# Cross-attention and expert layers on eight cores: the mean taken off after the transposes, values scaled as they leave PSUM, x of the second tile added in PSUM

## The chip, the cores and the metric

One Trainium2 chip, eight cores, one launch. Each core computes 256 of the 2048 tokens and shares nothing with the others; every core loads the same weights and context. The metric is device microseconds of the slowest core. A core has TensorE (PE, matmuls), VectorE (DVE), ScalarE (ACT), GpSimd (POOL) and SyncE (SP, here only DMA issue).

## The reference

```python
x = x + tanh(g_xattn) * xattn(layernorm(x), ctx)     # x 2048x256, ctx 1601x192
x = x + tanh(g_ffn) * ffn(layernorm(x))
# xattn: q = xn @ Wq + bq; k = ctx @ Wk + bk; v = ctx @ Wv + bv
#        softmax(q k^T / sqrt(32)) @ v @ Wo + bo      (one softmax over 1601 keys, over all 256 columns)
# ffn, two rounds: router, top 2 of 6 experts, softmax of the two gates;
#        each unit: h = x Wup + bup; a = silu(h Wg + bg) * h; a Wdown + bdown
#        two shared units beside the six experts; y = rmsnorm(x + z) * norm_w
```

## The kernel before, in words

All of it is straight-line code with semaphores, one instruction list for each engine, written out by hand. A core has two tiles (t = 0, 1) of 128 tokens. A precise fp32 operand is held as a high part (the tensor cast to fp32r) and a low part (the tensor minus its high part), and one product is three passes. High parts are mostly ACT's, low parts DVE's or POOL's. Matmuls on plain fp32 operands run as two records each in the trace.

**Front.** SP issues x, the attention weights in parts (query weights first, then key weights), the context transposed (`y_raw`, four blocks of 400 keys, each as a 128-row part and a 64-row part `YB`), the context by rows (`yn_raw`, three parts), and then the weights of the experts. DVE takes mean and variance of x (L674 to L679), POOL the root (L429). PE transposes x (L1022), ACT copies it to `xn_t` (L519). The query is computed from raw x: two matmuls give the column sums of the query weights (L1028), four give the raw query (L1036), two tiny transposes turn mean and standard deviation into a two-row operand (L1047, `moments_t` L521), and one two-row matmul for each half adds minus mean times sums and standard deviation times bias (L1041). The missing factor 1/std is folded into the scale of the softmax. The two halves leave PSUM by ACT (L523) and DVE (L700), and PE multiplies them with the key weights into three score operands A, E, B (L1058, `Z_ORDER`), so that keys themselves are never computed.

**Scores.** For each tile and block of keys, five passes (L1093). Context blocks are converted to fp32r first: POOL does the 128-row parts of blocks 0 and 1 (L436) and the 64-row part of block 1 (L439), ACT the 64-row part of block 0 and all of blocks 2 and 3 (L500, L505). DVE writes the low parts in a fixed order behind the query copy: block 0 (L691), its 64 rows (L696), block 1 (L691), then the low parts of the score operands (L704), then the rest, between them the maxima of the finished score banks (L720). Then come the maximum of the row (L725, L728), the exponentials of tile 0 on ACT (L541, L544), and its transposes on PE (L1114).

**Values.** ACT casts the three parts of `yn` (L509), POOL writes their low parts (L449), after DVE has finished all of the transposed context. Products of the probabilities with the context rows are L1127 (high) and L1131 (low), in four groups for each tile; the fourth group of tile 0 needs the third part of `yn`. The result leaves by two DVE instructions (`values`, L761 and L763), is transposed (L1141), and is multiplied by the product of value and output weights (`attention_out`). The sum of the probabilities stands in a spare column of `u32`, which carries the bias.

**Norm before the experts.** `residual(t)` (L774) scales the attention output by tanh over the sum and adds x, both in PSUM; L777 to L783 take the statistics; POOL's `ln_root` (L426) the root; `normed(t)` (L787) the result; PE transposes (L1161), ACT and DVE split (L587, L829). PE is kept occupied across waits by products of ones that nobody reads (`keep_warm`, L1013): 12 at the start, 3 between the value transposes of tile 1 and its output product, 19 behind that product. POOL writes the low parts of the experts' weights (L469) all along; the first `BEFORE_NORM` = 5 of 22 stand in its list in front of the two roots.

**Experts.** Two rounds of eight units, nearly all of it L993.

## Time and profile before

| | us |
|---|---|
| median of 3 runs (lowest, highest) | 117.83 (117.63, 118.06) |
| the profiled execution | 117.99 |
| span of its slowest core, core 2 | 116.2 |
| spans of all cores | 114.8 to 116.2 |

The span is the time from a core's first to its last instruction; the run's time is 1.8 us more. Starts in the views are microseconds from the span's start, and each core has its own. A bracket at the end of a row of the timeline tells how long the engine sat idle before it and what released it.

### The profile page before, as it was taken

The numbers are of one execution on the slowest core, as the hardware profiler recorded it, in microseconds if no ns is written. First come the engines' busy times: TensorE is split into PE (matmuls) and PEld (weight loads), VectorE is DVE, ScalarE is ACT, GpSimd is POOL, SyncE is SP. The second block draws the span as 40 slices with busy tenths as digits, with TensorE's granted clock in tenths as the row PEclk, the third lists the DMA queues.
The fourth block names the chain that finished last, engine by engine and source line by source line (L and its number), as shares of the span: only waits on it lengthen the run. The fifth ranks groups of instructions, "written<-read, shape, count | busy, mean of one in ns | idle before, by whom it ended". The sixth has DMA issues, their size and how long they took to land.

```text
span 116.2 us, 2326 instructions; the slowest of 8 cores (114.8 to 116.2 us)
## 1 busy us (share of the span) xinstructions
PE 109.4 (94%) x813; PEld 103.3 (89%) x813; DVE 83.8 (72%) x216; ACT 70.8 (61%) x158; POOL 47.3 (41%) x61
## 2 busy tenths in 40 slices
PE   5999999999999999999999999999999999999940
PEld 5556899899988999999999999969999999999930
DVE  0333999847778539969885889753896988588892
ACT  3304697996599767987766655323574754544530
POOL 7446209964098999997404307200000000000220
PEclk9999999999999999999999999999999999999999
DMA  2999989999999100000000000000000000000002
GB/s 74 219 248 238 317 273 265 241 262 310 291 343 323 49 3 0 0 0 6 0 0 0 6 0 0 0 3 0 6 0 0 0 0 6 3 0 0 0 0 90
DMA packets 7417, 10.38 MB, mean 89 GB/s; under 512 B 1111, under 2 KB 3822, under 8 KB 7406
## 3 DMA queue, kind: packets, MB, share of 16 engines
q1 hardware_dynamic: 7258, 10.23, 30.3%
q8 instruction: 6, 0.10, 0.4%
q14 instruction: 5, 0.04, 0.1%
q10 hardware_dynamic: 148, 0.02, 0.1%
HBM read 9.98 MB, written 0.26 MB: 88 GB/s over the span
## 4 chain that ended last, share of the span: by engine, by line
PE 72%; DVE 13%; ACT 4%; DMA 4%; issue 3%; POOLq 1%; SPq 0%; POOL 0%; ACTq 0%; DVEq 0%
PE ps L993 51%; PE ps L1127 4%; DMA wa<-w_att 4%; PE ps L1013 4%; PE ps L1114 3%; DVE yk L691 2%; PE ps L1131 2%; DVE yk L696 2%; DVE bmax L720 2%; PE ps L1036 2%; PE ps L1028 2%; PE ps L1070 1%; ACT prob L541 1%; ACT sg L609 1%; PE ps L1270 1%
## 5 line engine op out<-in xcount | busy, mean ns | idle before, releaser
L469 POOL TENSOR_TENSOR w_lo<-w_raw,w_hi 128x512 fp32r<-128x512 f32 x22 | 27.9, 1296 | 16.6 <-ACT w_hi L513 16.6
L838 DVE SCALAR_TENSOR_TENSOR h_lo<-ps,colp,h_hi 128x256 fp32r<-128x256 f32 x32 | 14.0, 478 | 9.0 <-ACT h_hi L601 8.9
L609 ACT ACTIVATE sg<-ps,colp 128x256 f32<-128x256 f32 x32 | 13.4, 471 | 7.2 <-PE ps L993 7.1
L601 ACT ACTIVATE h_hi<-ps,colp 128x256 fp32r<-128x256 f32 x32 | 13.4, 473 | 7.1 <-PE ps L993 6.7
L993 PE MATMUL ps<-h_hi,w_hi 128*128 128x256 f32 x64 | 16.9, 287 | 0.1
L993 PE MATMUL ps<-xT_hi,w_hi 128*128 128x256 f32 x64 | 17.0, 288 | 0.0
L993 PE MATMUL ps<-xT_hi,w_lo 128*128 128x256 f32 x64 | 16.7, 283 | 0.0
L993 PE MATMUL ps<-h_hi,w_lo 128*128 128x256 f32 x64 | 16.5, 280 | 0.0
L489 POOL TENSOR_TENSOR a_lo<-aa,a_hi 128x256 fp32r<-128x256 f32 x2 | 1.5, 740 | 33.5 <-ACT a_hi L620 33.4
L993 PE MATMUL ps<-w_hi,a_hi 128*128 128x256 f32 x56 | 14.5, 280 | 0.0
L993 PE MATMUL ps<-w_lo,a_hi 128*128 128x256 f32 x56 | 14.4, 280 | 0.0
L850 DVE SCALAR_TENSOR_TENSOR ps<-ps,colp,sg 128x256 f32<-128x256 f32 x24 | 10.6, 488 | 4.5 <-ACT sg L609 4.4
L993 PE MATMUL ps<-xT_lo,w_hi 128*128 128x256 f32 x64 | 12.9, 282 | 0.0
L513 ACT CAST w_hi<-w_raw 128x512 fp32r<-128x512 f32 x22 | 12.8, 623 | 0.0
L993 PE MATMUL ps<-h_lo,w_hi 128*128 128x256 f32 x64 | 12.7, 279 | 0.0
L993 PEld LDWEIGHTS ps<-h_hi,w_hi 128*128 128x128 f32 x64 | 12.1, 188 | 0.5 <-DVE a_lo L862 0.3
L993 PEld LDWEIGHTS ps<-xT_hi,w_lo 128*128 128x128 f32 x64 | 12.2, 190 | 0.0
L993 PEld LDWEIGHTS ps<-xT_hi,w_hi 128*128 128x128 f32 x64 | 12.2, 190 | 0.0
L993 PEld LDWEIGHTS ps<-h_hi,w_lo 128*128 128x128 f32 x64 | 12.1, 189 | 0.0
L626 ACT CAST a_hi<-ps 128x512 fp32r<-128x512 f32 x12 | 7.0, 587 | 7.3 <-DVE ps L850 7.3
L993 PE MATMUL ps<-w_hi,a_lo 128*128 128x256 f32 x56 | 11.2, 281 | 0.0
L993 PEld LDWEIGHTS ps<-w_lo,a_hi 128*128 128x128 f32 x56 | 10.6, 188 | 0.0
(157 smaller groups left out, 242.1 us busy)
## 6 DMA issues: line engine op xcount, KB each, us to landing
w_raw<-w_ffn SPq DMA_DIRECT2D x22, 256.0 KB, 9.2
wa<-w_att SPq DMA_DIRECT2D x3, 256.0 KB, 7.3
y_raw<-ctxT SPq DMA_DIRECT2D x3, 200.0 KB, 7.1
yn_raw<-ctx SPq DMA_DIRECT2D x1, 576.0 KB, 9.0
yn_raw<-ctx SPq DMA_DIRECT2D x1, 384.0 KB, 9.4
wa<-w_att SPq DMA_DIRECT2D x1, 320.0 KB, 6.9
y_raw<-ctxB SPq DMA_DIRECT2D x3, 100.0 KB, 7.1
yn_raw<-ctx SPq DMA_DIRECT2D x1, 288.0 KB, 8.8
```

Source lines behind the costliest of these rows:

```text
L469: nc.gpsimd.tensor_tensor(w_lo[s][:, mat(m)], w_raw[s][:, mat(m)], f(w_hi[s][:, mat(m)]), ALU.subtract).then_inc(w_split_lo[s], 1)
L513: nc.scalar.copy(w_hi[s][:, mat(m)], w_raw[s][:, mat(m)]).then_inc(w_split_hi[s], 1)
L601: nc.scalar.activation(h_hi[:, n % 2, c, :], ps[:, H_BANKS[n % 3], c * TOK:c * TOK + TOK], ACT.Identity, bias=colp[:, BU + C * k + c:BU + ...
L609: nc.scalar.activation(sg[:, n % 2, c, :], ps[:, G_BANKS[n % 2], c * TOK:c * TOK + TOK], ACT.Silu, bias=colp[:, BG + C * k + c:BG + C * k ...
L626: nc.scalar.copy(a_hi[:, m % 3], activations(r, k)).then_inc(a_act, C)
L691: nc.vector.tensor_tensor(yk[:, Y_LO, lo:hi], raw_block(b)[:, 0], f(yk[:, Y, lo:hi]), ALU.subtract).then_inc(y_lo, 1)
L838: nc.vector.scalar_tensor_tensor(out=h_lo[:, n % 2, c, :], in0=ps[:, H_BANKS[n % 3], c * TOK:c * TOK + TOK], scalar=colp[:, BU + C * k + c ...
L850: nc.vector.scalar_tensor_tensor(out=dst, in0=ps[:, H_BANKS[n % 3], c * TOK:c * TOK + TOK], scalar=colp[:, BU + C * k + c:BU + C * k + c + 1],
L993: last = nc.tensor.matmul(dst, left, right, start=(start and i == 0), stop=(stop and i == len(pairs) - 1))
L1013: nc.tensor.matmul(ps[:, bank, 0:WARM], warm_rows[:, 0:P], warm_rows[:], start=True, stop=True)
L1114: m = nc.tensor.transpose(ps[:, SCORE[t][i], n * P:n * P + P], prob[t][:, kb * P:kb * P + P], ident[:])
L1127: nc.tensor.matmul(ps[:, U_BANK[t], 0:2 * DC], pT_hi[t][:, kb * P:kb * P + P], yn[:, kb, :, :].rearrange("p h d -> p (h d)"), start=(kb == ...
```

## The change

- Query. The mean is spread along the partitions by two transposes of a repeated column (`across`) into PSUM; ACT's copy of the transposed x goes to `x_turned`, and DVE subtracts the mean (`xn_t`). The weight sums (L1028), the moments and their two-row matmuls (L1041) are gone. The standard deviation is spread the same way, copied to `std_rows` by ACT, and DVE adds it times the query bias (a column of `colp`) as each half of the query leaves PSUM. Both halves are now DVE's. The load of the bias rows is gone. PE has three fillers behind the mean, and one behind the query.
- POOL waits for the scale of the softmax before it clears three buffers. The 128-row part of context block 0 goes from POOL to ACT.
- The key product takes A, B, E in its first half. The first score passes alternate between the tiles.
- The third part of `yn` is cast by POOL in front of its low part, not by ACT in front of the exponentials.
- Values are multiplied by tanh over sum as they leave PSUM; the spare column holds tanh. x of tile 1 is added in PSUM by one fp32 matmul with the identity, x of tile 0 by a plain addition.
- Fillers: 1 in place of 3 in front of the output product of tile 1, and 12 in place of 19 behind it.
- Four weight lows stand in front of the norm's roots, not five.

Declarations, buffers and the host's list of inputs are left out of the diff.

```diff
@@ -73,7 +73,7 @@
 LATE_SETS = (5, 6)
 SPLIT_ORDER = [(0, 0), (1, 0), (0, 1), (1, 1), (1, 2), (2, 0), (3, 0), (2, 1), (0, 2), (4, 0), (3, 1), (1, 3),
                (5, 0), (4, 1), (2, 2), (6, 0), (5, 1), (3, 2), (6, 1), (4, 2), (5, 2), (6, 2)]
-BEFORE_NORM = 5
+BEFORE_NORM = 4
 
 BQ = 0
 BU = BQ + C
@@ -90,8 +90,8 @@
 TWO_HI, TWO_LO = 31, 96
 
 
-MOMENT_BANK, SUMS_BANK = 5, 4
-LN_BANKS, Q_BANKS, Z_BANKS, VO_BANK = (0, 3), (1, 2), (0, 3, 1), 6
+MEAN_BANK, STD_BANK = 5, 4
+LN_BANKS, Q_BANKS, Z_BANKS, VO_BANK = (0, 3), (1, 2), (3, 1, 2), 6
 SCORE = ((4, 5, 6, 7), (0, 1, 2, 3))
 SCORE_ORDER = [(0, 0), (1, 0), (0, 1), (0, 2), (0, 3), (1, 1), (1, 2), (1, 3)]
 U_BANK, UT_BANK, OUT_BANK = (4, 7), 5, (6, 4)
...
@@ -427,14 +429,13 @@
 
             pool.wait_ge(ln_var, TILES)
             nc.gpsimd.tensor_tensor(rstd[:, 0, :], var[:, 0, :], half[:].broadcast_to([P, TILES]), ALU.pow).then_inc(ln_rs, TILES)
+            pool.wait_ge(rs_done, 1)
             nc.gpsimd.memset(tri[:], 0.0).then_inc(zeroed, 1)
             nc.gpsimd.memset(wp[:], 0.0).then_inc(zeroed, 1)
             nc.gpsimd.memset(u32[:], 0.0).then_inc(zeroed, 1)
-            for b in (0, 1):
-                lo, hi = SB[b]
-                pool.wait_ge(ld_y[b], 16)
-                nc.gpsimd.tensor_copy(yk[:, Y, lo:hi], raw_block(b)[:, 0]).then_inc(y_hi[b], 1)
             lo, hi = SB[1]
+            pool.wait_ge(ld_y[1], 16)
+            nc.gpsimd.tensor_copy(yk[:, Y, lo:hi], raw_block(1)[:, 0]).then_inc(y_hi[1], 1)
             pool.wait_ge(ld_yb[1], 16)
             nc.gpsimd.tensor_copy(yk[0:DR, YB::2, lo:hi], raw_block(1)[0:DR, 1:2].broadcast_to([DR, 2, hi - lo])).then_inc(yb_hi[1], 1)
             pool.wait_ge(zeroed, 6)
@@ -445,7 +446,12 @@
                 nc.gpsimd.memset(wp[:, :, column:column + 1], 2.0).then_inc(twos, 1)
             pool.wait_ge(yb_lo, len(SB))
             for h in range(len(YN_PART)):
-                pool.wait_ge(yn_split_hi, h + 1)
+                if h == len(YN_PART) - 1:
+                    pool.wait_ge(ld_yn[h], 16)
+                    nc.gpsimd.tensor_copy(yn_part(yn[:, :, HI, :], h), yn_part(yn_raw[:, :, LO, :], h)).then_inc(yn_last_hi, 1)
+                    pool.wait_ge(yn_last_hi, 1)
+                else:
+                    pool.wait_ge(yn_split_hi, h + 1)
                 nc.gpsimd.tensor_tensor(yn_part(yn[:, :, LO, :], h), yn_part(yn_raw[:, :, LO, :], h), f(yn_part(yn[:, :, HI, :], h)),
                                         ALU.subtract).then_inc(yn_split_lo, 1)
 
@@ -513,19 +519,17 @@
                 nc.scalar.copy(w_hi[s][:, mat(m)], w_raw[s][:, mat(m)]).then_inc(w_split_hi[s], 1)
 
             nc.scalar.dma_start(colp[:], cols).then_inc(ld_cols, 16)
-            nc.scalar.dma_start(bq_rows[:], b_q).then_inc(ld_bq, 16)
             for c in range(C):
                 act.wait_ge(x_mm, c + 1)
-                nc.scalar.copy(xn_t[:, c, :], ps[:, LN_BANKS[c], 0:TOK]).then_inc(x_act, 1)
-            act.wait_ge(mom_mm, 1)
-            nc.scalar.copy(moments_t[:], ps[0:2, MOMENT_BANK, 0:TOK]).then_inc(mom_act, 1)
-            act.wait_ge(q_mm, 1)
-            nc.scalar.copy(q32[:, 0, :], ps[:, Q_BANKS[0], 0:TOK]).then_inc(q_act, 1)
+                nc.scalar.copy(x_turned[:, c, :], ps[:, LN_BANKS[c], 0:TOK]).then_inc(x_act, 1)
+            act.wait_ge(std_mm, 1)
+            nc.scalar.copy(std_rows[:], ps[:, STD_BANK, 0:TOK]).then_inc(std_act, 1)
 
             def keys_high(part):
                 act.wait_ge(z_mm, Z_ORDER.index(part) + 1)
                 nc.scalar.copy(zt[:, part, :], ps[:, Z_BANKS[part], 0:TOK]).then_inc(z_act, 1)
 
+            context_high_a(0)
             context_high_b(0)
             for part in Z_ORDER:
                 keys_high(part)
@@ -559,7 +563,6 @@
                 for s, m in SPLIT_ORDER[first:end]:
                     set_high(s, m)
 
-            rows_high(2)
             exponent(0)
             for i in range(4):
                 probs_high(0, i)
@@ -667,8 +670,6 @@
         def _(dve):
             nc.vector.memset(f(warm_rows[:]), 1.0).then_inc(warm_done, 1)
 
-            nc.vector.memset(minus[:, 0:1], -1.0).then_inc(minus_done, 1)
-            nc.vector.memset(minus[:, 1:2], 0.0).then_inc(minus_done, 1)
             dve.wait_ge(ld_x, 16)
             for t in range(TILES):
                 nc.vector.bn_stats(bn6[:, 0, t, :], x_in[:, t, :]).then_inc(ln_st, 1)
@@ -677,13 +678,15 @@
                 nc.vector.bn_aggr(mv[:, 0, t, :], bn6[:, 0, t, :]).then_inc(ln_ag, 1)
             dve.wait_ge(ln_ag, TILES)
             nc.vector.tensor_scalar(var[:, 0, :], mv[:, 0, :, 1], LN_EPS, None, ALU.add).then_inc(ln_var, TILES)
+            for c in range(C):
+                dve.wait_ge(x_act, c + 1)
+                dve.wait_ge(mean_mm, 1)
+                nc.vector.tensor_tensor(xn_t[:, c, :], x_turned[:, c, :], ps[:, MEAN_BANK, 0:TOK],
+                                        ALU.subtract).then_inc(x_centred, 1)
             dve.wait_ge(ln_rs, TILES)
             dve.wait_ge(ln_var, TILES)
-            nc.vector.tensor_tensor(mv[:, 0, :, 1], var[:, 0, :], rstd[:, 0, :], ALU.mult).then_inc(ln_done, TILES)
+            nc.vector.tensor_tensor(std[:], var[:, 0, :], rstd[:, 0, :], ALU.mult).then_inc(ln_done, TILES)
             nc.vector.tensor_scalar(score_scale[:], rstd[:, 0, :], SCALE, None, ALU.mult).then_inc(rs_done, 1)
-            dve.wait_ge(sums_mm, 1)
-            dve.wait_ge(ld_bq, 16)
-            nc.vector.tensor_tensor(wq_rows[:], ps[0:2, SUMS_BANK, 0:D], bq_rows[:], ALU.add).then_inc(rows_done, 1)
 
             def context_low_a(b):
                 lo, hi = SB[b]
@@ -696,8 +699,12 @@
                 nc.vector.tensor_tensor(yk[DR:P, YB, lo:hi], raw_block(b)[0:DR, 1], f(yk[0:DR, YB, lo:hi]),
                                         ALU.subtract).then_inc(yb_lo, 1)
 
-            dve.wait_ge(q_mm, C)
-            nc.vector.tensor_copy(q32[:, 1, :], ps[:, Q_BANKS[1], 0:TOK]).then_inc(q_dve, 1)
+            dve.wait_ge(ld_cols, 16)
+            for e in range(C):
+                dve.wait_ge(q_mm, e + 1)
+                dve.wait_ge(std_act, 1)
+                nc.vector.scalar_tensor_tensor(out=q32[:, e, :], in0=std_rows[:], scalar=colp[:, BQ + e:BQ + e + 1],
+                                               in1=ps[:, Q_BANKS[e], 0:TOK], op0=ALU.mult, op1=ALU.add).then_inc(q_dve, 1)
 
             def keys_low(part, rows_, column):
                 dve.wait_ge(z_act, Z_ORDER.index(part) + 1)
@@ -734,33 +741,36 @@
                 nc.vector.tensor_tensor(pT_lo[t][:, k0:k0 + n], ps[:, SCORE[t][i], 0:n], f(pT_hi[t][:, k0:k0 + n]),
                                         ALU.subtract).then_inc(t_dve, 1)
 
-            def weight_sum(t):
-                return u32[:, t, SUM_COL:SUM_COL + 1]
-
             def total(t):
 
                 one = slice(t, t + 1)
                 dve.wait_ge(s_exp, 2 * t + 2)
-                if t == 0:
-                    dve.wait_ge(zeroed, 6)
-                nc.vector.tensor_scalar(weight_sum(t), rsum[:, one], rsum2[:, one], None, ALU.add).then_inc(sum_done, 1)
+                nc.vector.tensor_scalar(tsum[:, one], rsum[:, one], rsum2[:, one], None, ALU.add).then_inc(sum_done, 1)
 
             def inverse(t):
 
                 one = slice(t, t + 1)
                 dve.wait_ge(sum_done, t + 1)
-                nc.vector.reciprocal(rinv[:, one], weight_sum(t)).then_inc(inv_done, 1)
+                nc.vector.reciprocal(rinv[:, one], tsum[:, one]).then_inc(inv_done, 1)
                 dve.wait_ge(inv_done, t + 1)
                 if t == 0:
                     dve.wait_ge(tanh_done, 1)
                 nc.vector.tensor_scalar(scale_out[:, one], rinv[:, one], tanh_g[:, 0:1], None, ALU.mult).then_inc(gate_done, 1)
 
+            def gate_column():
+                dve.wait_ge(zeroed, 6)
+                dve.wait_ge(tanh_done, 1)
+                nc.vector.tensor_copy(u32[:, :, SUM_COL:SUM_COL + 1], tanh_g[:, 0:1].unsqueeze(1).broadcast_to([P, TILES, 1])).then_inc(gate_set, 1)
+
             def values(t):
 
                 dve.wait_ge(u_mm, t + 1)
-                nc.vector.tensor_copy(u_low[:, t, 0:DC], ps[:, U_BANK[t], DC:2 * DC]).then_inc(u_part, 1)
+                dve.wait_ge(gate_done, t + 1)
+                nc.vector.tensor_scalar(u_low[:, t, 0:DC], ps[:, U_BANK[t], DC:2 * DC], scale_out[:, t:t + 1], None,
+                                        ALU.mult).then_inc(u_part, 1)
                 dve.wait_ge(u_part, t + 1)
-                nc.vector.tensor_tensor(u32[:, t, 0:DC], ps[:, U_BANK[t], 0:DC], u_low[:, t, 0:DC], ALU.add).then_inc(u_dve, 1)
+                nc.vector.scalar_tensor_tensor(out=u32[:, t, 0:DC], in0=ps[:, U_BANK[t], 0:DC], scalar=scale_out[:, t:t + 1],
+                                               in1=u_low[:, t, 0:DC], op0=ALU.mult, op1=ALU.add).then_inc(u_dve, 1)
 
             def values_low(t):
                 dve.wait_ge(uT_act, t + 1)
@@ -770,10 +780,9 @@
             def residual(t):
 
                 dve.wait_ge(o_mm, t + 1)
-                dve.wait_ge(gate_done, t + 1)
-                nc.vector.scalar_tensor_tensor(out=attended(t), in0=attended(t), scalar=scale_out[:, t:t + 1],
-                                               in1=x_in[:, t, :], op0=ALU.mult, op1=ALU.add).then_inc(o_x2, 1)
-                dve.wait_ge(o_x2, t + 1)
+                if t == 0:
+                    nc.vector.tensor_tensor(attended(t), attended(t), x_in[:, t, :], ALU.add).then_inc(o_x2, 1)
+                    dve.wait_ge(o_x2, 1)
                 nc.vector.bn_stats(bn6[:, 1, t, :], attended(t)).then_inc(ln_st, 1)
 
             def variance(t):
@@ -800,6 +809,8 @@
             probs_low(0, 2)
             probs_low(0, 3)
             total(0)
+            inverse(0)
+            gate_column()
             values(0)
             probs_low(1, 0)
             probs_low(1, 1)
...
@@ -1022,38 +1032,33 @@
                     m = nc.tensor.transpose(ps[:, LN_BANKS[c], t * P:t * P + P], x_in[:, t, c * P:c * P + P], ident[:])
                 m.then_inc(x_mm, 1)
 
+            def across(bank, column):
+                for t in range(TILES):
+                    m = nc.tensor.transpose(ps[:, bank, t * P:t * P + P], column(t).broadcast_to([P, P]), ident[:])
+                return m
+
+            pe.wait_ge(ln_ag, TILES)
+            across(MEAN_BANK, lambda t: mv[:, 0, t, 0:1]).then_inc(mean_mm, 1)
+            keep_warm(WARM_MEAN, SCORE[0][3])
+
             pe.wait_ge(ld_wa[0], 16)
-            pe.wait_ge(minus_done, 2)
             for c in range(C):
-                m = nc.tensor.matmul(ps[0:2, SUMS_BANK, 0:D], minus[:], wa[:, WQ + c * D:WQ + c * D + D],
-                                     start=(c == 0), stop=(c == C - 1))
-            m.then_inc(sums_mm, 1)
-
-            def query(e):
-                for c in range(C):
-                    pe.wait_ge(x_act, c + 1)
+                pe.wait_ge(x_centred, c + 1)
+                if c == C - 1:
+                    pe.wait_ge(ln_done, TILES)
+                    across(STD_BANK, lambda t: std[:, t:t + 1]).then_inc(std_mm, 1)
+                for e in range(C):
                     start = WQ + c * D + e * P
-                    nc.tensor.matmul(ps[:, Q_BANKS[e], 0:TOK], wa[:, start:start + P], xn_t[:, c, :], start=(c == 0), stop=False)
-
-            def query_moments(e):
-                pe.wait_ge(mom_act, 1)
-                pe.wait_ge(rows_done, 1)
-                nc.tensor.matmul(ps[:, Q_BANKS[e], 0:TOK], wq_rows[:, e * P:e * P + P], moments_t[:],
-                                 start=False, stop=True).then_inc(q_mm, 1)
-
-            query(0)
-            pe.wait_ge(ln_done, TILES)
-            for t in range(TILES):
-                m = nc.tensor.transpose(ps[0:2, MOMENT_BANK, t * P:t * P + P], mv[:, 0, t, :], ident[:])
-            m.then_inc(mom_mm, 1)
-            query(1)
-            for e in range(C):
-                query_moments(e)
+                    m = nc.tensor.matmul(ps[:, Q_BANKS[e], 0:TOK], wa[:, start:start + P], xn_t[:, c, :],
+                                         start=(c == 0), stop=(c == C - 1))
+                    if c == C - 1:
+                        m.then_inc(q_mm, 1)
+            keep_warm(1, SCORE[0][3])
 
             pe.wait_ge(ld_wa[1], 16)
             for c in range(C):
-                pe.wait_ge(q_act if c == 0 else q_dve, 1)
-                for part in Z_ORDER:
+                for part in ((A, B, E), Z_ORDER)[c]:
+                    pe.wait_ge(q_dve, C if part == E else c + 1)
                     start = WK + c * KW + {A: 0, B: P, E: P + DR}[part]
                     m = nc.tensor.matmul(ps[:, Z_BANKS[part], 0:TOK], wa[:, start:start + P], q32[:, c, :],
                                          start=(c == 0), stop=(c == C - 1))
@@ -1096,13 +1101,11 @@
                     m.then_inc(s_mm, 1)
 
 
-            every, last = range(len(PASSES)), len(PASSES) - 1
+            every = range(len(PASSES))
             pe.wait_ge(one_rows, 1)
-            for t in range(TILES):
-                scores(t, 0, range(last - 1))
-            for n in (last - 1, last):
+            for which in ((0, 1), (2,), (3,), (4,)):
                 for t in range(TILES):
-                    scores(t, 0, (n,))
+                    scores(t, 0, which)
             for t, b in SCORE_ORDER[2:]:
                 scores(t, b, every)
 
@@ -1137,9 +1140,14 @@
                 pe.wait_ge(u_dve, t + 1)
                 if t == 0:
                     pe.wait_ge(t_dve, 2)
+                    pe.wait_ge(gate_set, 1)
                 for c in range(C):
                     m = nc.tensor.transpose(ps[:, UT_BANK, t * D + c * P:t * D + c * P + P], u32[:, t, c * P:c * P + P], ident[:])
                 m.then_inc(uT_mm, 1)
+
+            def add_input(t):
+                pe.wait_ge(u_dve, 1)
+                nc.tensor.matmul(attended(t), ident[:], x_in[:, t, :], start=True, stop=False)
 
             def attention_out(t):
                 pe.wait_ge(uT_act, t + 1)
...
@@ -1171,9 +1179,10 @@
                 value_product(1, i)
             attention_out(0)
             value_transposes(1)
-            keep_warm(WARM_GAP, SCORE[1][1])
+            add_input(1)
+            keep_warm(1, SCORE[1][1])
             attention_out(1)
-            keep_warm(WARM_NORM + WARM_GAP, SCORE[1][1])
+            keep_warm(WARM_NORM - 4, SCORE[1][1])
             input_transposes(0, 0)
             keep_warm(WARM_GAP, SCORE[1][1])
             input_transposes(0, 1)
...
```

## Rows read from the trace of the kernel before

**Rows 1.** The page's busy line: microseconds, share of the span, instructions.

```profile
PE 109.4 (94%) x813; PEld 103.3 (89%) x813; DVE 83.8 (72%) x216; ACT 70.8 (61%) x158; POOL 47.3 (41%) x61
```

**Rows 2.** The view of the cores: span and mean granted clock.

```profile
core 0: 115.1 us, clock 0.995
...
core 2: 116.2 us, clock 1.000
```

**Rows 3.** The chain of waits, core 2: start us, us, what.

```profile
5.45 1.87 PE ps L1028 x4
...
8.59 0.86 PE ps L1036 x4
...
10.98 1.10 DVE yk L691
...
12.71 0.58 DVE yk L691
...
19.49 1.45 ACT prob L541 x2
...
36.16 2.27 PE ps L1013 x19
...
39.58 0.39 PE ps L1270 x2
```

**Rows 4.** The chain of waits, core 1.

```profile
5.26 0.95 PE ps L1028 x4
```

**Rows 5.** Timeline, core 2, 0 to 25 us; bracket: idle before, releaser.

```profile
4.87 0.80 ACT L519 COPY xn_t<-ps 128x256 f32<-128x256 f32 x2 [1.83 <-PE ps L1022]
...
9.27 0.52 POOL L436 CAST yk<-y_raw 128x400 fp32r<-128x400 f32 x1 [2.27 <-DMA y_raw<-ctxT]
...
9.39 1.13 PE L1041 MATMUL ps<-moments_t,wq_rows 2*128 2x256 f32 x4
...
10.10 0.52 POOL L436 CAST yk<-y_raw 128x400 fp32r<-128x400 f32 x1 [0.31 <-DMA y_raw<-ctxT]
...
10.39 0.86 ACT L505 CAST yk<-y_raw 64x800 fp32r<-64x800 f32 x1
...
10.80 0.85 POOL L439 CAST yk<-y_raw 64x800 fp32r<-64x800 f32 x1 [0.18 <-DMA y_raw<-ctxB]
10.89 1.18 DVE L691 TENSOR_TENSOR yk<-y_raw,yk 128x400 fp32r<-128x400 f32 x1
...
13.77 0.53 ACT L500 CAST yk<-y_raw 128x400 fp32r<-128x400 f32 x1
...
17.53 5.85 POOL L449 TENSOR_TENSOR yn<-yn_raw,yn 128x1152 fp32r<-128x1152 f32 x3 [5.25 <-DVE yk L696]
```

**Rows 6.** Timeline, core 0, 4 to 12.7 us.

```profile
10.04 0.52 POOL L436 CAST yk<-y_raw 128x400 fp32r<-128x400 f32 x1 [0.66 <-DMA y_raw<-ctxT]
...
11.02 1.11 DVE L691 TENSOR_TENSOR yk<-y_raw,yk 128x400 fp32r<-128x400 f32 x1
```

**Rows 7.** Timeline, core 2, 25 to 40 us.

```profile
25.09 0.88 PE L1127 MATMUL ps<-yn,pT_hi 128*128 128x384 f32 x4
...
34.29 0.44 PE L1141 MATMUL ps<-ident,u 128*128 128x128 f32 x2
...
35.03 3.23 ACT L513 CAST w_hi<-w_raw 128x512 fp32r<-128x512 f32 x6
...
35.72 0.15 DVE L783 TENSOR_SCALAR var<-mv 128x1 f32<-128x1 f32 x1
...
36.20 0.49 DVE L774 SCALAR_TENSOR_TENSOR ps<-ps,scale_out,x_in 128x256 f32<-128x256 f32 x1 [0.33 <-PE ps L993]
...
36.76 0.55 POOL L426 TENSOR_TENSOR rstd<-var,half 128x1 f32<-128x1 f32 x1
...
38.23 0.55 DVE L787 TENSOR_SCALAR state<-ps,mv,rstd 128x256 f32<-128x256 f32 x1 [0.21 <-POOL rstd L426]
...
39.10 0.42 DVE L829 TENSOR_TENSOR xT_lo<-ps,xT_hi 128x256 fp32r<-128x256 f32 x1 [0.33 <-ACT xT_hi L587]
```

More of the change, by code:

```diff
@@ L101 @@
 WARM_START, WARM_GAP, WARM_NORM = 12, 3, 16
+WARM_MEAN = 3
 def weight_set(k):
@@ L137, in wait, with build @@
         eng.wait_ge(sem, value)
-def build(nc, x, ctxT, ctxB, ctx, w_att, b_q, b_o, w_ffn, cols, rows, w_router, b_down, norm_rows, out):
+def build(nc, x, ctxT, ctxB, ctx, w_att, b_o, w_ffn, cols, rows, w_router, b_down, norm_rows, out):
     with ExitStack() as stack:
@@ L172, in build @@
         rsum = sb("rsum", [P, TILES])
+        tsum = sb("tsum", [P, TILES])
         rsum2 = sb("rsum2", [P, TILES])
@@ L212, in build @@
         xn_t = sb("xn_t", [P, C, TOK])
-        moments_t = sb("moments_t", [2, TOK])
-        wq_rows = sb("wq_rows", [2, D])
-        bq_rows = sb("bq_rows", [2, D])
-        minus = sb("minus", [P, 2])
+        std = sb("std", [P, TILES])
+        x_turned = sb("x_turned", [P, C, TOK])
+        std_rows = sb("std_rows", [P, TOK])
         score_scale = sb("score_scale", [P, TILES])
@@ L282, in build @@
             "ld_cols", "ld_rows", "ld_norm", "ld_bo", "ld_small"))
-        ld_x, ld_bq = sem("ld_x"), sem("ld_bq")
-        minus_done, x_mm, x_act, sums_mm, rows_done, mom_mm, mom_act, rs_done = (sem(n) for n in (
-            "minus_done", "x_mm", "x_act", "sums_mm", "rows_done", "mom_mm", "mom_act", "rs_done"))
+        ld_x = sem("ld_x")
+        x_mm, x_act, mean_mm, x_centred, std_mm, std_act, rs_done = (sem(n) for n in (
+            "x_mm", "x_act", "mean_mm", "x_centred", "std_mm", "std_act", "rs_done"))
         ld_wa = [sem(f"ld_wa{n}") for n in range(len(ATT_PARTS))]
@@ L303, in build @@
             "ln_st", "ln_ag", "ln_var", "ln_rs", "ln_done"))
-        q_mm, q_act, q_dve, z_mm, z_act, z_dve = (sem(n) for n in ("q_mm", "q_act", "q_dve", "z_mm", "z_act", "z_dve"))
+        q_mm, q_dve, z_mm, z_act, z_dve = (sem(n) for n in ("q_mm", "q_dve", "z_mm", "z_act", "z_dve"))
         wvo_mm, wvo_sum, wvo_act, wvo_dve = (sem(n) for n in ("wvo_mm", "wvo_sum", "wvo_act", "wvo_dve"))
@@ L308, in build @@
         t_mm, t_act, t_dve = (sem(n) for n in ("t_mm", "t_act", "t_dve"))
-        sum_done, inv_done, gate_done, u_part, u_mm, u_dve, uT_mm, uT_act, uT_dve, o_mm, o_x2, x2_kept = (sem(n) for n in (
-            "sum_done", "inv_done", "gate_done", "u_part", "u_mm", "u_dve", "uT_mm", "uT_act", "uT_dve", "o_mm", "o_x2", "x2_kept"))
+        sum_done, inv_done, gate_done, gate_set, u_part, u_mm, u_dve, uT_mm, uT_act, uT_dve, o_mm, o_x2, x2_kept = (sem(n) for n in (
+            "sum_done", "inv_done", "gate_done", "gate_set", "u_part", "u_mm", "u_dve", "uT_mm", "uT_act", "uT_dve", "o_mm", "o_x2", "x2_kept"))
         xT_mm, xs_act, xs_dve = (sem(n) for n in ("xT_mm", "xs_act", "xs_dve"))
@@ L811, in _ @@
             probs_low(1, 3)
-            inverse(0)
             dve.wait_ge(wvo_act, 1)
@@ L1149, in attention_out @@
                 terms = [(uT_hi[:, t, c, :], uT_lo[:, t, c, :], wvo_hi[:, c, :], wvo_lo[:, c, :]) for c in range(C)]
-                passes(attended(t), with_stationary_high(terms), start=True)
+                passes(attended(t), with_stationary_high(terms), start=(t == 0))
                 pe.wait_ge(uT_dve, t + 1)
```

3 lines of the change are left out of this document (2 added, 1 removed).

## The prediction

> **What bounds the kernel now.** I read the page first: TensorE is busy 109.4 of 116.2 us [rows 1], so what counts is only where it waits or does filler work. The chain of waits then divides the span [rows 3]. From the start to the exponentials at 19.49 the end is set by a chain through the query and, from 10.98 on, through VectorE's low parts of the context; between 20.94 and 36.16 it is TensorE but for the eviction of tile 1's values; then come 2.27 us of fillers and the norm, and from the router's product at 39.58 TensorE is full to the tail. So the change can win in the front (up to 19.49) and in the norm (36.16 to 39.58). I compare core 2, the slowest [rows 2]; its execution took 117.99, 1.8 over the span.
>
> **Front, the query.** Removed from TensorE are two products with the weight sums (1.87 us on core 2, 0.95 on core 1 [rows 3, 4]) and two two-row matmuls (four records, 1.13 [rows 5]). Added are two pairs of transposes across, 0.44 a pair by the value transposes [rows 7], and fillers in gaps. On VectorE two subtractions appear, 0.42 each by a two-operand instruction of that size over PSUM, and both query halves are scalar forms, 0.49 each [rows 7]. New time: ACT's second copy of x ends at 5.67 [rows 5]; subtractions to about 6.6; the first half of the four raw products starts before that, and four records take 0.86 [rows 3], so with the spread of the deviation the last ends between 8.2 and 8.8, by whether the first run at core 2's slow pace. The two evictions end at 9.3 (9.1 to 9.7), where the chain before passes 10.98 [rows 3]. The query is 1.6 us early. ACT's copy of the deviation lies beside the last products. POOL's three clears wait for the softmax scale, and are over long before it has context to convert at 10.10 [rows 5].
>
> **Front, the context.** This earliness does not arrive in full. Context block 0 lands only at 9.27, where POOL's idle time ends on that DMA [rows 5]. ACT now converts its 128 rows (0.53) and then its 64 rows (0.86 [rows 5]), so to 10.66, and the low part of the 64 rows cannot start before. Block 1 lands at 10.10 and 10.80, and POOL still needs 0.52 and 0.85 for it. In that time VectorE and POOL hold each other up: VectorE's low part beside POOL's conversion took 1.18 us, on core 0 1.11, and 0.58 once POOL was done [rows 3, 5, 6]. The Trainium skill (SBUF — State Buffer, "Who interferes with whom") says that a VectorE instruction with two SBUF inputs contends with a GpSimd instruction that reads SBUF, and that issue order decides who blocks; the trace agrees, and by that rule too the block that moves to ACT stops contending while block 1 does not.
> Taking turns after 9.8: VectorE 0.57 (to 10.4), POOL 0.52 (10.9, but its last 0.15 does not block), VectorE 0.57 (11.35), POOL 0.85 (12.1), VectorE 0.57. The low part of block 1 ends at 12.5; before it was 13.29 [rows 3]. Behind it the same VectorE instructions follow in the same order up to the exponentials, the score operand that they need is ready at about 11.1, and TensorE, whose new order of first passes only removes a stall, keeps ahead. I take 0.8 us gained. Bounds: nothing, by core 0, where the two already took turns at 10.04 to 12.13 behind a late block 1 [rows 6]; and 1.4, if VectorE never waits (10.7 + 2 x 0.58 = 11.85). 0.8 lies nearer to the row in which the two meet in this order.
> ACT's third cast no longer stands before the exponentials; on core 2 these wait for VectorE anyhow: nothing.
>
> **Values.** POOL's new cast has 768 columns: 0.52 for 400 [rows 5] makes 0.8 to 1.0. The low parts took 5.85 us from 17.53. They now start near 17.0, when ACT's first cast is done, and end by 23.9; the fourth group that needs them starts at 25.09 [rows 7] less 0.8, that is 24.3. Hidden by 0.4; with a front gain above 1.2 it begins to cost, and then it returns to TensorE what exceeds that. Inverse and the gate's column go into VectorE's idle time before the values of tile 0. The two evictions of tile 1's values stand on the path: a scalar form in place of the plain one, 0.49 against 0.42 at 256 columns [rows 7], so 0.05 each at 192: **+0.1**. The identity product (two records, 0.43) and one filler (0.12, as 19 took 2.27) start behind the value transposes at about 34.5 and end by 35.05; ACT's next cast starts at 35.03 [rows 7], so its copy that TensorE awaits ends there too. Nothing; without that cover 0.1 to 0.4.
>
> **Norm.** Let T be the end of tile 1's output product, 36.16 before.
> - Tile 1: the scale-and-add, 0.49 at T+0.04, goes. From its end to the end of `normed(1)` (38.23 + 0.55) are 2.09 us [rows 7]; that ends at T+2.13, not T+2.62.
> - Tile 0: its variance was ready at 35.87, but the root began at 36.76, behind a weight low [rows 7]. With four lows ahead it runs from about T-0.2 to T+0.35. VectorE now ends tile 1's variance at T+0.9, so `normed(0)` lies at T+0.9 to T+1.45, and 12 fillers end at T+1.43. Before, TensorE was in fillers until T+2.27 [rows 3].
> - What is late next is ACT. Transposes of tile 0 end at T+1.9, but six weight casts run 3.23 us from 35.03, to T+2.10 [rows 7], and keep that place. The high copy then ends at T+2.5, behind `normed(1)` on VectorE the low (0.42 [rows 7]) at T+2.95. The router's product starts at T+3.0, against 39.58, T+3.42 [rows 3]. Tile 1's own copy ends at about the same time.
> So **-0.4**. Bounds: 0 if ACT's casts come later still, 0.6 if they don't hold it up. The weight low that moved behind the roots is used four groups of 12 products later, 5.8 us at 0.12 each: hidden, 1.3 if it weren't.
>
> **Sum.** 117.99 - 0.8 + 0.1 - 0.4 = 116.9 for the profiled execution. That one lies 0.16 above the median of 117.83: **116.7**.
>
> **Rivals.**
> - *VectorE never waits for POOL.* Front gain 1.4, of which the third context part takes back 0.2 at most; 116.1 to 116.3. For it: on core 2 the contention hangs on tenths of a microsecond. Against it: cores 0 and 2 both have it.
> - *The context's arrival is the bound.* Block 1 lands, then two turns each, whatever the query does. Core 0 speaks for it, but it isn't the slowest core [rows 2, 6]. Front gain 0 to 0.2, norm 0.4: 117.3 to 117.5.
> - *The norm gives nothing,* since ACT's casts or a VectorE order decides; the front stays: 117.1.
> - *TensorE falls to half its pace (slower).* Place: behind T. The change takes 7 + 2 fillers away, about 1.1 us of work, where TensorE waits for the norm. The same two products of the weight sums took 1.87 us on core 2, which had waited, and 0.95 on core 1 [rows 3, 4]: 1.2 against 2.4 GHz by pace, though the mean granted clock is given as 1.00 and 0.995 for whole cores [rows 2]. Each product of 0.12 would cost 0.12 more; from 9 such products on the gain is gone, and a spell over the 20 to 24 of the first unit costs 2.4 to 2.9 and gives 119.2 to 119.6. Against it: the waits left between the fillers are no longer than before. The Trainium skill (TensorE: Matmul & The Clock Gate, "What's actually happening") puts it that "the default state is throttled, and activity releases the throttle"; by it this rival is possible with every filler removed.
>
> **How the numbers follow.** Forecast 0.52, its own range 116.4 to 117.1. Free VectorE 0.18, arrival 0.13, norm without gain 0.11, slower pace or a POOL cast several times its price 0.06. What a measurement can tell from no change is 0.3%, 0.35 us: faster means below 117.48, slower above 118.18. Arrival gives the chance of "same" nearly half of its weight, the clock all of "slower". The range 115.9 to 117.4 leaves out the clock and the upper end of arrival.
>
> **What would show it.** Exponentials of tile 0 on core 2-like cores at 18.7, not 19.5, with the low parts of block 0 and 1 stretched beside POOL; the query's second half ready at 9.3, idle VectorE behind it. The router's first low product 3.0 us behind the end of tile 1's output product, ACT's cast ahead of the high copy. The fourth value group of tile 0 without a wait on POOL. I am wrong if the exponentials start before 18.3 or after 19.2, if that distance is still 3.4, or if 12 products of the first unit take longer than 1.5 us.

## The result: 0.7% slower

The changed kernel takes 118.62 us (16 runs, 117.79 to 119.19), the kernel before 117.85 (16 runs, 117.54 to 119.1). The ratio is 1.0067, 95% interval 1.0047 to 1.0087. The forecast was 116.7 in a range of 115.9 to 117.4, so the sign is wrong, not only the size. The profiled execution took 118.86. Medians in this document are over all executions, while a ratio leaves out those in a slower state (four cores long at a lower clock, or over 1.5% above the fastest), so that the two need not match.

The busy line of the page after answers [rows 1]:

```profile
PE 108.4 (93%) x804; PEld 103.0 (88%) x804; DVE 85.6 (73%) x216; ACT 69.9 (60%) x157; POOL 47.9 (41%) x61
```

TensorE has 1.0 us less to do, and the span still grew from 116.2 to 117.1: idle time was added. The view of the cores after answers [rows 2]:

```profile
core 3: 117.1 us, clock 0.996
...
core 6: 114.6 us, clock 1.000
```

The cores lie 2.5 us apart, where they lay 1.4 apart before. The granted clock is as before, so the loss is not the clock's. The chain of waits after, core 3 (start, us, what), answers [rows 3]:

```profile
2.10 8.04 DMA y_raw<-ctxT
...
10.70 0.87 ACT yk L511
...
11.59 0.73 DVE yk L699
...
12.35 1.11 DVE yk L694
...
19.68 1.45 ACT prob L545 x2
...
39.35 0.39 PE ps L1279 x2
39.74 1.53 PE ps L1003 x12
...
56.27 0.22 PE ps L1286 x2
56.48 0.81 issue
57.30 2.38 PE ps L1003 x18
59.68 0.12 PE ps L1258
```

I cut this chain into three stretches that can be compared on every core: from the span's start to the exponentials of tile 0 (L541 before, L545 after), from there to the first up products (the entry of 12 products, 39.74 here, 39.96 on core 2 before), and from there to the end.

| stretch, us | before | after |
|---|---|---|
| start to exponentials: slowest core; mean of eight | 19.49; 18.68 | 19.68; 18.50 |
| exponentials to first up product | 20.46 | 20.05 |
| first up product to the end | 76.24 to 76.38 | 77.1 to 77.36 |

The second stretch gained 0.41, on every core within 0.05. The first gained 0.2 in the mean and nothing in the slowest core. The third lost 1.0 (0.8 on core 6). It lies wholly in the experts, where the change edits no line. The chain of before, core 2, has no idle time at its place:

```profile
39.96 1.54 PE ps L993 x12
...
56.50 0.22 PE ps L1277 x2
56.72 2.11 PE ps L993 x18
58.83 0.12 PE ps L1249
```

From the transposes of the router's weights to the entry behind the 18 products are 2.33 us before (58.83 - 56.50) and 3.41 after (59.68 - 56.27). What the engines do at that place, timeline of after, core 3 (PEld is TensorE's load of the operand that stays in it):

```profile
52.98 2.59 POOL L475 TENSOR_TENSOR w_lo<-w_raw,w_hi 128x512 fp32r<-128x512 f32 x2
...
54.03 1.58 DVE L925 CAST wp<-rt_wf 128x24 fp32r<-128x24 f32 x1
...
55.65 0.17 DVE L927 TENSOR_TENSOR wp<-rt_wf,wp 128x12 f32<-128x12 f32 x1
55.73 0.88 DVE L860 SCALAR_TENSOR_TENSOR ps<-ps,colp,sg 128x256 f32<-128x256 f32 x2
...
56.10 0.38 PE L1286 MATMUL ps<-ident,wp 128*128 128x128 f32 x2
...
56.52 0.68 DVE L872 TENSOR_TENSOR a_lo<-ps,a_hi 128x512 fp32r<-128x512 f32 x1
56.70 0.59 ACT L629 CAST a_hi<-ps 128x512 fp32r<-128x512 f32 x1 [1.87 <-DVE ps L860]
...
57.27 0.19 PEld L1003 LDWEIGHTS ps<-h_hi,w_hi 128*128 128x128 f32 x1 [1.02 <-issue]
57.30 0.36 PE L1003 MATMUL ps<-h_hi,w_hi 128*128 128x256 f32 x1 [0.81 <-issue]
```

and of before, core 2:

```profile
49.44 5.09 POOL L469 TENSOR_TENSOR w_lo<-w_raw,w_hi 128x512 fp32r<-128x512 f32 x4
...
54.27 0.30 DVE L915 CAST wp<-rt_wf 128x24 fp32r<-128x24 f32 x1
...
54.60 0.17 DVE L917 TENSOR_TENSOR wp<-rt_wf,wp 128x12 f32<-128x12 f32 x1
54.68 0.88 DVE L850 SCALAR_TENSOR_TENSOR ps<-ps,colp,sg 128x256 f32<-128x256 f32 x2
...
55.47 0.68 DVE L862 TENSOR_TENSOR a_lo<-ps,a_hi 128x512 fp32r<-128x512 f32 x1
...
56.34 0.38 PE L1277 MATMUL ps<-ident,wp 128*128 128x128 f32 x2
...
56.48 0.36 PE L993 MATMUL ps<-h_hi,w_hi 128*128 128x256 f32 x1
```

The router's copy of 24 columns is 0.30 us long before and 1.58 after. Before, POOL's unbroken run of weight lows ends at 54.53, the copy at 54.57; after, POOL's run ends at 55.57 and the copy at 55.61. The copy ends with POOL both times. The rest of the way to TensorE is VectorE's own list: the subtraction, two multiplications (L860) and the low part of unit 2's activations (L872; units are counted from 0), which ends at 57.20. The view names no releaser for TensorE ("issue"), but the kernel makes the gate product of unit 4 wait for that low part, as both use one PSUM bank. The load for that product starts at 57.27, and the product at 57.30. ACT's cast, which ends at 57.29, is not what TensorE waits for: on all eight cores the load starts 0.07 or 0.08 behind the end of L872, and 0.01 to 0.03 ahead of the cast's end. From the start of the transposes to the start of that product are 0.14 us before and 1.20 after. These 1.06 are the loss; only 0.81 of them show as idle, since the transposes are counted until 56.48.

Seven of eight cores have such a copy (1.52 to 1.58). On core 6 the copy takes 0.28 and the subtraction behind it 1.21 in place of 0.17.

### The profile page after: what moved, and what is told of

It reads as the page before. It is cut to its first block, busy times and chain, and to the rows that moved or that the text cites. A ratio compares the mean times of both kernels' runs of the same rounds, so it can differ in the third digit from the quotient of the medians.

```text
span 117.1 us, 2308 instructions; the slowest of 8 cores (114.6 to 117.1 us)
## 1 busy us (share of the span) xinstructions
PE 108.4 (93%) x804; PEld 103.0 (88%) x804; DVE 85.6 (73%) x216; ACT 69.9 (60%) x157; POOL 47.9 (41%) x61
## 2 busy tenths in 40 slices
DMA packets 7413, 10.38 MB, mean 89 GB/s; under 512 B 1109, under 2 KB 3818, under 8 KB 7402
## 4 chain that ended last, share of the span: by engine, by line
PE 65%; DVE 13%; ACT 8%; DMA 7%; issue 3%; SPq 1%; POOLq 1%; POOL 0%; ACTq 0%; DVEq 0%
PE ps L1003 50%; DMA y_raw<-ctxT 7%; PE ps L1130 4%; ACT w_hi L519 3%; PE ps L1117 3%; PE ps L1134 2%; DVE yk L699 2%; DVE yk L694 2%; DVE bmax L727 2%; PE ps L1023 2%; PE ps L1075 1%; ACT prob L545 1%; ACT sg L612 1%; PE ps L1279 1%; DVE acc L948 1%
## 5 line engine op out<-in xcount | busy, mean ns | idle before, releaser
L860 DVE SCALAR_TENSOR_TENSOR ps<-ps,colp,sg 128x256 f32<-128x256 f32 x24 | 10.6, 487 | 4.4 <-ACT sg L612 4.3
L1003 PE MATMUL ps<-h_lo,w_hi 128*128 128x256 f32 x64 | 12.7, 279 | 0.0
```

The costliest lines, as they stand in the source:

```text
L860: nc.vector.scalar_tensor_tensor(out=dst, in0=ps[:, H_BANKS[n % 3], c * TOK:c * TOK + TOK], scalar=colp[:, BU + C * k + c:BU + C * k + c + 1],
L1003: last = nc.tensor.matmul(dst, left, right, start=(start and i == 0), stop=(stop and i == len(pairs) - 1))
```

## The experiments

Theory A: the long copy is the price of the fourth weight low. With four lows ahead of the roots instead of five, fourteen stand in one run behind them, not thirteen, and POOL is still at it when VectorE comes to the router's copy. Rival: something else of the change (values, norm, timing) shifted the experts' order. For the front, the rivals of the prediction stood: the context's arrival, or turns between VectorE and POOL. A ratio is always to the kernel before, measured together with it.

### One low held back; five lows; each half of the change alone

`hold`: POOL's 17th low waits for the router's second instruction.

```diff
-            for s, m in SPLIT_ORDER[BEFORE_NORM:]:
+            for i, (s, m) in enumerate(SPLIT_ORDER[BEFORE_NORM:], BEFORE_NORM):
+                if i == HOLD:          # HOLD = 16
+                    pool.wait_ge(r_ready, 2)
                 set_low(s, m)
```

> The changed kernel, but POOL waits for the router's two copies of round 0 (L925, L927) before it writes the low part of the 17th weight matrix. Theory 'lock': a POOL weight low that runs on holds up the tiny VectorE copy behind it by 1.3 us, and TensorE loses 0.8 us idle plus some 0.25 at the next gate product. Then the copy takes about 0.3 us, the idle piece behind L1286 is gone, and the time falls by about 1.0 from 118.6, to 117.5 to 117.7. Rival 'pace or ACT': TensorE waits there for something else (ACT's weight casts, or it lost its pace after the shorter fill); then the time stays at 118.4 to 118.8.

Measured: ratio 0.9963 (0.9935 to 0.9992), 117.73 us. Timeline of this kernel, core 3:

```profile
52.36 0.18 DVE L928 CAST wp<-rt_wf 128x24 fp32r<-128x24 f32 x1
...
52.83 3.80 POOL L476 TENSOR_TENSOR w_lo<-w_raw,w_hi 128x512 fp32r<-128x512 f32 x3 [1.48 <-DVE wp L930]
```

POOL idles 1.48 us, the copy takes 0.18, TensorE has no gap, and the third stretch is back at 76.3. The second stays at 20.05.

`bn5`: the kernel after with one number put back.

```diff
-BEFORE_NORM = 4
+BEFORE_NORM = 5
```

> The changed kernel with five weight lows in front of the norm's roots again. Theory 'lock': POOL's unbroken run of weight lows ends 1.25 us earlier and no longer covers the router's copies; that returns up to 1.0 us, and the norm's roots start 0.1 to 0.3 later: 117.7 to 118.0. Rival 'pace or ACT': 118.6 or, with the later roots, 118.8.

Measured: 0.995 (0.9915 to 0.9985), 117.66 us; copy 0.18, no gap, the second stretch 20.19. So four lows bring 0.14 to the norm, and cost 1.0 behind it.

`norm_only` and `front_only`: the kernel before with only the edits of values and norm (four lows), and with only those of query and context (five lows). In both the other half of the diff is left out.

> The kernel before with only the part on values and norm (scale at eviction, x of tile 1 in PSUM, fillers, four weight lows ahead). Theory 'lock': this part alone brings the collision: 0.3 gained in the norm and 1.0 lost at the router, 118.4 to 118.7 against 117.85. Rival 'front': the loss comes from the late context in the front; then this one is faster than before, 117.4 to 117.6.

Measured: 1.0109 (1.0056 to 1.0161), 120.24 us, slower than theory A's 118.4 to 118.7. The long copy is there on seven cores (1.52 to 1.55); on core 2 the subtraction pays (1.21), as on core 6 of after. The gaps are 0.56 to 0.79, and the second stretch is 20.05. Part of the loss is not of this edit: in the profiled execution the query weights landed at 6.1 on core 7, its weight sums took 1.86, its first four raw query records 2.01, against 0.86 [rows 3], and its exponentials started at 21.10. Four of the twelve executions took 118.56 to 118.78, the other eight 120.0 or more. I use the distances of this run, not its time.

> The kernel before with only the part on the query and the context (mean by transposes, bias at eviction, block 0 on ACT, third cast of the rows on POOL, new order of the first passes). Theory 'arrival': the mean core gains about 0.4 us, and the slowest core nothing, as its context lands late: 117.6 to 117.9 against 117.85, with spans of the cores farther apart than before. Rival 'full gain in the front' (my forecast's term): 117.0 to 117.1. Rival 'front loses': 118.3 or more.

Measured: 0.9965 (0.993 to 1.0), exponentials at 17.69 to 19.33, second stretch 20.46. In this one execution the front is worth 0.1 in the mean and 0.2 in the slowest core. Over all executions that the ratio uses, the mean of the cores' spans is 115.42 against 115.67 before and the slowest core's 116.18 against 116.28, and the cores lie 1.70 apart, before 1.24: the mean core gains more than the slowest.

### The number alone in the kernel before, and the norm without it

`bn4_only` is the kernel before with `BEFORE_NORM = 4`; `norm5_only` is `norm_only` with 5.

> The kernel before with one number changed: four weight lows in front of the norm's roots, not five. Theory 'lock': POOL's unbroken run of lows ends 1.25 us later and covers the router's copies of round 0; the copy takes about 1.5 us, not 0.3, and the time rises by 0.8 to 1.0, to 118.7 to 119.0, without any other part of the change. Rival 'norm timing' (the collision needs the norm to be earlier as well): 117.7 to 118.0.

Measured: 1.0072 (1.0048 to 1.0096), the whole loss of the change from one digit. Core 3, timeline:

```profile
37.22 17.56 POOL L469 TENSOR_TENSOR w_lo<-w_raw,w_hi 128x512 fp32r<-128x512 f32 x14
...
53.29 1.52 DVE L915 CAST wp<-rt_wf 128x24 fp32r<-128x24 f32 x1
```

POOL's run ends at 54.78, the copy at 54.81. The copy is 1.52 to 1.54 on all cores, the gap 0.76 to 0.78, and the second stretch is 20.46: without the other edits one low fewer ahead of the roots gives the norm nothing. (This profiled execution took 120.80, as core 5 started its exponentials only at 21.27; the ratio does not use it, and the distances are the same on all cores.)

> The kernel before with the part on values and norm, but still five weight lows in front of the roots. Theory 'lock': no collision, exponentials to the first up product 20.2 us, not 20.46: 0.25 to 0.3 faster than before. Rival 'norm timing' (TensorE earlier by 0.3 is enough for the collision): 118.5 and more.

Measured: 0.9948 (0.9921 to 0.9976), 117.56 us, second stretch 20.19, copy 0.18. The edits of values and norm, with five lows, are the part of the change that pays. `bn5`, which has the front's edits as well, stands at 0.995: what these add in time can't be told from nothing.

### The front: which of its inputs is late

In the kernel before, the exponentials start 8.47 to 8.76 us behind the last query copy on all eight cores: the query set the time. After, that distance spreads from 8.63 to 10.38, while the distance from the start of POOL's conversion of block 1's 64 rows (L440) is 7.49 to 8.15, and from its end 6.64 or 6.65 on six cores and 7.24 on the other two. Three kernels on `bn5` move one input each.

`ctx_act`: context block 0 is issued by ACT as its first DMA, not by SP behind the attention weights.

```diff
             attention_weights(1)
-            context_block(0)
...
+            nc.scalar.dma_start(y_raw[:, 2 * lo:lo + hi], ctxT[:, lo:hi]).then_inc(ld_y[0], 16)
+            nc.scalar.dma_start(y_raw[0:DR, lo + hi:2 * hi], ctxB[:, lo:hi]).then_inc(ld_yb[0], 16)
             nc.scalar.dma_start(colp[:], cols).then_inc(ld_cols, 16)
```

> The changed kernel with five lows in front of the roots, and context block 0 (both parts) issued on ACT's queue at the start, not behind the weights on SP's. Theory 'arrival': the front of the slowest core is set by the landing of context blocks 0 and 1; SP's later issues move up by 1 us, block 0 lands 0.5 to 1 us earlier, and the exponentials start 0.3 to 0.8 earlier: 116.9 to 117.4 where five lows alone gave 117.66. Rival 'bandwidth': the bytes ahead are the same, so block 1 lands when it did: 117.5 to 117.8. Rival 'lock in the front' (VectorE and POOL taking turns bounds it, whenever the context comes): the same, 117.6.

Measured: 1.016 (1.0114 to 1.0205), the opposite of what I expected. Chain of waits, core 3:

```profile
1.18 7.00 DMA wa<-w_att
...
8.22 2.08 PE ps L1054 x4
...
10.72 1.71 PE ps L1054 x4
```

The query weights, not touched by the edit, now land at 8.18 on this core (1.18 + 7.00). The query products start between 6.2 and 8.2 on the eight cores; in `bn5` they start between 5.9 and 6.4. On this core they run at about half pace (four records 2.08 and 1.71, against 0.86 [rows 3]), and so do the first four on the three other cores that start at 7.6 or later. The exponentials start between 18.3 and 21.9.

`keys_first`: VectorE makes the low parts of two score operands ahead of the low part of context block 1.

```diff
-            context_low_a(1)
             keys_low(A, slice(0, P), A_LO)
             keys_low(E, slice(0, ONE_LO + 1), E)
+            context_low_a(1)
```

> The changed kernel with five lows in front of the roots (117.66), and on VectorE the two low parts of the score operands moved ahead of the low part of context block 1. Theory 'turns': in the new front VectorE waits for POOL's conversion of block 1 (0.5 us of its 1.1), and this wait can be filled by 0.66 us of work that needs no context; the exponentials start 6.8 to 7.3 us behind POOL's conversion of block 1's 64 rows, not 7.5 to 7.8, and the time falls by 0.3 to 0.6, to 117.1 to 117.4. Rival 'score operands late': they are ready only after block 1, and VectorE waits for them instead: 117.6 to 117.9.

Measured: 0.9957 (0.9919 to 0.9995), 117.45 us; exponentials 17.49 to 19.17, mean 18.25. Chain of waits, core 4, the one with the late context:

```profile
2.58 8.29 DMA y_raw<-ctxB
...
12.39 0.75 DVE zt L711 x2
13.14 0.48 DVE yk L694
```

The low part of block 1 now takes 0.48 here, not 1.11, since POOL is done. Five of eight cores start their exponentials 9.04 to 9.06 behind the query, so there the arrival no longer counts; but where the query set the time in after, the distance was 8.63 to 8.65, so on such cores the edit costs 0.4. On the three other cores the distance from the start of POOL's conversion is 6.83 to 7.24, as theory "turns" had it.

`y_first`: SP issues context block 0 ahead of the key weights.

```diff
-            attention_weights(1)
             context_block(0)
+            attention_weights(1)
```

> The changed kernel with five lows in front of the roots, and context block 0 issued ahead of the key weights on SP's queue. Theory 'arrival, block 1': what sets the exponentials is the landing of block 1, behind the same bytes as before; block 0's low parts are done earlier and that leaves POOL free of one turn: 0 to 0.3 faster than 117.66. Rival 'key weights': these land 1 us later, behind the query (9.0), and TensorE waits for them: 117.8 to 118.3. Rival 'arrival, block 0': block 0 counts, and the time falls by 0.5 or more.

Measured: 0.9952 (0.9925 to 0.9978), 117.27 us. The exponentials start at 18.16 to 18.73. In these single executions the slowest core gains 1.0 against `bn5` (19.70), and the fastest loses 0.4. Over all executions that the ratios use, the cores lie 0.95 apart, in `bn5` 1.36. So the arrival is at least a large part of what spread the cores. The key weights came late too, as one rival had it: TensorE waited for them 0.6 to 1.3 us on every core.

What `keys_first` and `y_first` do is seen in the exponentials, not in the time: their ratios, 0.9957 and 0.9952, are that of `bn5`, 0.995, within the intervals.

### What adds up

`both` is `hold` and `keys_first` together, with four lows; `best` adds `y_first`.

> The changed kernel (four lows in front of the roots) with the hold of POOL behind the router's copies and with the score operands' low parts ahead of block 1. Theory 'lock' and 'turns' add up: 20.05 us from the exponentials to the first up product, 76.3 from there to the end, the front as with the moved low parts alone: 117.0 to 117.4, against 118.6 for the change and 117.9 for the kernel before. Rival: the gains hide each other, 117.6.

Measured: 0.9927 (0.9899 to 0.9955), 117.22 us: faster than before and after. It is the lowest ratio of all, but its interval overlaps those of `bn5`, `norm5_only`, `keys_first` and `y_first`. Exponentials at 17.64 to 18.84, second stretch 20.05, third 76.3.

> The kernel after, with POOL's 17th low held until the router's second copy, VectorE's score operands ahead of the low part of context block 1 in its list, and SP's issue of context block 0 ahead of the key weights. If the three gains add up, as theory A says (copy held up by POOL 1.0; a late context block 0 sets the exponentials of the slowest core, here landed some 0.5 us earlier): exponentials of tile 0 start at 17.6 to 18.4 on all cores, the spread of the cores stays under 1 us, from there 20.05 to the first up product and 76.3 to the end, time 116.7 to 117.0. If the front is bound by one chain only, as rival B says (the query, or VectorE's number of instructions before the maximum), the two front edits give no more together than the better one alone: 117.05 to 117.3, as the kernel with only the score operands ahead. If the key weights, issued behind block 0, hold TensorE up (rival C), the key product starts over 0.4 us after the query copies, and the time is 117.3 or more.

Measured: 0.9994 (0.9943 to 1.0046), the profiled execution 117.55 against 116.97 of `both`. Rival C held: the key product starts late on every core, and the time is above 117.3. Chain of waits, core 0:

```profile
2.68 7.12 DMA wa<-w_att
...
9.85 2.01 PE ps L1066 x8
...
19.17 1.45 ACT prob L548 x2
```

The key weights, issued behind context block 0, land at 9.8, and the key product waits for them 1.5 us (0.7 to 1.5 on the eight cores). In `y_first` it waited nearly as long (0.6 to 1.3). The difference is in VectorE's list. The low parts of the two score operands, timeline of `best` and then of `y_first`, core 0:

```profile
12.28 0.85 DVE L714 TENSOR_TENSOR zt<-ps,zt 128x256 fp32r<-128x256 f32 x2 [2.43 <-ACT zt L533]
```

```profile
12.32 0.85 DVE L711 TENSOR_TENSOR zt<-ps,zt 128x256 fp32r<-128x256 f32 x2 [0.67 <-ACT zt L530]
```

They start at the same time, but in `y_first` the low part of block 1 is done by then (11.65), while in `best` it stands behind them and starts at 13.05; VectorE idles 2.43 us with TensorE. The exponentials start at 18.71 to 19.30 on the eight cores, the slowest 0.6 later than in `y_first`. Two edits, each of which had brought the slowest core's exponentials forward in its own profile, took away each other's slack.

## Why the prediction was wrong, point by point

- **Weight low, the step that failed.** It said: "The weight low that moved behind the roots is used four groups of 12 products later, 5.8 us at 0.12 each: hidden". I asked who uses the moved result, and not what the longer run of its engine holds up. Nobody waited for the low. POOL's run became one low longer (1.3 us). Counted from the exponentials of its own core, it ends at 35.89 after (55.57 - 19.68) and at 35.04 before (54.53 - 19.49), while VectorE, by the norm's gain, comes to the copy at 34.35, not 34.78. That cost 1.0 us on seven cores and 0.8 on core 6: shown by `hold`, `bn5` and, alone in the kernel before, by `bn4_only`. Moreover the copy was already 0.30 long before, against 0.18 without POOL, and ended together with POOL's run: the trace of before held the warning. What I had priced for the front, VectorE and POOL holding each other up, bears here too. The Trainium skill (SBUF — State Buffer, "Who interferes with whom") says of a copy or cast of VectorE in a two-port mode that whoever issues first has the shared ports for the whole instruction, and the other blocks. The trace agrees that the copy is held, with 1.58 against 0.18, but not on how long: it was held past the end of the low that was running when it came, to the end of the next. In which mode the copy ran, no run here shows.
- **Front, 0.8, too large by 0.8 in the slowest core.** Its first half was right: the query is ready at 8.7 to 9.3, where it was 9.4 to 11.0, and POOL and VectorE do take turns (1.11 for the low part, 1.17 for POOL's conversion). The exponentials of the slowest core started at 19.68, beyond the 19.2 that was named as a sign of being wrong. But the 0.8 was worked out for the arrivals of core 2, 9.27 and 10.10 [rows 5]. On the changed kernel's slowest core the blocks were used from 10.17 and 11.38 on:

```profile
8.44 0.87 DVE L706 SCALAR_TENSOR_TENSOR q<-std_rows,colp,ps 128x256 f32<-128x256 f32 x2 [1.84 <-PE ps L1052]
...
10.17 0.53 ACT L506 CAST yk<-y_raw 128x400 fp32r<-128x400 f32 x1 [1.86 <-DMA y_raw<-ctxT]
...
11.38 0.52 POOL L438 CAST yk<-y_raw 128x400 fp32r<-128x400 f32 x1 [3.88 <-DMA y_raw<-ctxT]
...
11.87 1.17 POOL L440 CAST yk<-y_raw 64x800 fp32r<-64x800 f32 x1
```

  (timeline of after, core 3). The rival "context's arrival is the bound" held for the front (its time, 117.3 to 117.5, knew nothing of the lows). I gave it 0.13 because core 0, which spoke for it, was not the slowest core. Once the query is early, the core with the latest context becomes the slowest, and that is not always the same core (3 here, 4 in `keys_first`).
- **Values, +0.1, right.** From the exponentials to the end of tile 1's output product are 16.81 us after (36.49 - 19.68) and 16.67 before (36.16 - 19.49). The two evictions take 0.43 each, not 0.37; POOL's third cast 0.82 in a forecast of 0.8 to 1.0. Its last low part ends at 24.47, forecast 23.9, and the products that use it run from 25.44 without a wait.
- **Norm, -0.4, right in its mechanism, 0.56 in size.** The timeline of after, core 3, answers [rows 7]:

```profile
35.35 3.22 ACT L519 CAST w_hi<-w_raw 128x512 fp32r<-128x512 f32 x6
...
36.09 0.40 PE L1003 MATMUL ps<-wvo_hi,uT_lo 128*128 128x256 f32 x2
...
36.27 0.54 POOL L428 TENSOR_TENSOR rstd<-var,half 128x1 f32<-128x1 f32 x1 [0.54 <-DVE var L792]
...
39.35 0.39 PE L1279 MATMUL ps<-wr,xT_lo 128*128 128x6 f32 x2
```

  T, the end of tile 1's output product, is 36.49 (36.09 + 0.40), and the router's low product starts at T+2.86, forecast T+3.0, against T+3.42 before. That is 0.56 gained, near the upper bound of 0.6. ACT is the late one, as said: its six casts end at T+2.08, forecast T+2.10, and its high copy follows. With values the net was forecast at -0.3 and is -0.41. I credited the whole norm to its edits; `bn5` shows that 0.14 of it hang on having four lows ahead of the roots, not five.
- **Half pace behind T, the slower rival, did not come.** Twelve products of the first unit take 1.53 after and 1.54 before. The changed kernel is slower for a reason that was not on the list: all of the chance for slower stood on the clock, so it rested on the wrong mechanism. The sign set for the clock, over 1.5 us, was no use: the kernel before meets it too.

Made again by the steps: front 0 to +0.2, values and norm -0.4, POOL's run +1.0, which is +0.6 to +0.8; measured are +0.77 in the medians.

Still open: why the copy does not get in at the boundary of two lows at 54.27, though it had been waiting since 54.03, and why on core 6 the subtraction behind it pays instead. That `ctx_act` delays the query weights is measured; whether it is the order of the queues or the load on them was not tried apart.

## What to carry to other kernels

Where a change makes one engine's unbroken run longer, look for every instruction of the other engines that falls beside its new end and shares something with it, not only for the user of the result; an instruction that is already longer than its twin elsewhere marks the place. When a gain lifts one input of a stage, work the other inputs out for the core on which they are latest. One digit deep in a list can outweigh the rest of a change: try the list edits apart from the others.

## What was not expected of the hardware

A VectorE copy of 24 columns (0.18 us alone) waited up to 1.4 us beside POOL's back-to-back subtractions of 1.3 us each, across a boundary between two of them, while VectorE's multiplications of PSUM beside the same run kept their 0.44 each (0.88 for two). ACT started on the same context block between 7.7 and 10.2 on the eight cores of one execution of the changed kernel. Context transfers of 200 and 100 KB, issued early on a second queue, went with a start of the query products at up to 8.2, not 6.4.
